# Loads of Wq and Wk ahead of x, with normalisation, turning and the split of Wv placed anew, in a routed attention block

**Profile.** How to read it: one execution, slowest core, us unless ns; L and a number is a source line. 1 busy time by engine, 2 the same in 40 slices (tenths; PEclk the granted TensorE clock), 3 DMA queues, 4 the chain that set the end, 5 groups by cost and what they waited for, 6 DMA issues and landing times.

```text
span 195.6 us, 2174 instructions; the slowest of 8 cores (193.2 to 195.6 us)
## 1 busy us (share of the span) xinstructions
PE 185.6 (95%) x836; PEld 151.0 (77%) x836; DVE 121.5 (62%) x202; ACT 68.6 (35%) x116; POOL 52.2 (27%) x48
## 2 busy tenths in 40 slices
PE   6968899959999999999999999999999999999993
PEld 6745788837888888888887888888888888888893
DVE  2488768994312234455696688999663699962241
ACT  5236544512233512321441666664221297000000
POOL 2457803950000000044340145440000078500000
PEclk9999699996999999999999999999999999999998
DMA  6999600000000000008994000192000101021111
GB/s 121 279 303 358 227 10 0 0 0 0 3 0 0 2 0 0 3 3 228 225 266 136 3 0 0 53 281 94 3 0 0 55 0 55 3 107 54 54 54 54
DMA packets 7434, 14.84 MB, mean 76 GB/s; under 512 B 1408, under 2 KB 1920, under 8 KB 7296
## 3 DMA queue, kind: packets, MB, share of 16 engines
q1 hardware_dynamic: 6272, 10.52, 17.0%
q0 software_dynamic: 1152, 4.19, 8.5%
HBM read 12.61 MB, written 2.10 MB: 75 GB/s over the span
## 4 chain that ended last, share of the span: by engine, by line
PE 83%; DVE 9%; DMA 3%; POOL 1%; SPq 1%; ACT 1%; issue 0%
PE ps L714 55%; PE ps L824 23%; DVE xn L473 6%; DMA xn<-x 3%; PE ps L739 2%; PE ps L778 2%; DVE st L464 1%; PE ps L726 1%; POOL rstd L305 1%; DVE h_lo L456 1%; POOL rstd L303 1%; PE ps L799 1%; PE ps L786 0%; PE ps L806 0%; PE ps L792 0%
## 5 line engine op out<-in xcount | busy, mean ns | idle before, releaser
L824 PE MATMUL ps<-V_hi,PT_hi 128*128 128x512 f32 (+1 forms) x72 | 26.6, 370 | 0.0
L824 PE MATMUL ps<-V_hi,PT_lo 128*128 128x512 f32 (+1 forms) x72 | 26.4, 366 | 0.0
L824 PE MATMUL ps<-V_lo,PT_hi 128*128 128x512 f32 (+1 forms) x72 | 26.4, 366 | 0.0
L714 PE MATMUL ps<-yT_hi,xnT_hi 128*128 128x512 f32 x64 | 25.3, 396 | 0.0
L714 PE MATMUL ps<-yT_hi,xnT_lo 128*128 128x512 f32 x64 | 25.2, 394 | 0.0
L714 PE MATMUL ps<-yT_lo,xnT_hi 128*128 128x512 f32 x64 | 25.2, 394 | 0.0
L328 POOL DMA_INDIRECT rows<-expert_table,expert x8 | 8.7, 1091 | 52.4 <-DVE expert L545 43.7
L341 POOL TENSOR_TENSOR total<-total,st_keys 128x512 f32<-128x512 f32 x12 | 18.1, 1506 | 8.9 <-ACT st_keys L404 8.2
L389 ACT ACTIVATE st_keys<-ps 128x512 f32<-128x512 f32 x16 | 9.6, 598 | 28.8 <-PE ps L714 27.7
L456 DVE TENSOR_TENSOR PT_lo<-st_keys,PT_hi 128x512 fp32r<-128x512 f32 x16 | 18.8, 1190 | 0.0
L824 PEld LDWEIGHTS ps<-V_hi,PT_lo 128*128 128x128 f32 x72 | 13.6, 189 | 2.3
(11 more groups left out here) (109 smaller groups left out, 368.1 us busy)
## 6 DMA issues: line engine op xcount, KB each, us to landing
xres<-x SPq DMA_DIRECT2D x1, 2048.0 KB, 10.4
out<-xres SPq DMA_DIRECT2D x7, 256.0 KB, 2.0
wk_raw<-Wk SPq DMA_DIRECT2D x4, 256.0 KB, 6.0
xn<-x SPq DMA_DIRECT2D x2, 512.0 KB, 7.3
w1g_raw<-W1g SPq DMA_DIRECT2D x4, 256.0 KB, 9.4
xn<-x SPq DMA_DIRECT2D x1, 1024.0 KB, 11.5
wv_raw<-WvT SPq DMA_DIRECT2D x1, 1024.0 KB, 11.6
wq_raw<-Wq SPq DMA_DIRECT2D x3, 256.0 KB, 6.7
```

What stands on the lines that cost most here:

```text
L714: mm = pe.matmul(dst, stat(a, k), mov(m, k), start=(k == 0 and s == 0), stop=(k == KC - 1 and s == 2))
L824: mm = pe.matmul(dst, PT[n][a][:, c, first:first + P], V[m][:, c, cols], start=(c == 0 and s == 0), stop=(c == NT - 1 and s == 2))
```

**Old kernel.**

| | before |
|---|---|
| median time, us (3 runs: 197.18 to 199.42) | 197.91 |
| time of the profiled execution, us | 197.41 |
| its span, slowest core (core 2), us | 195.6 |
| spans of the eight cores, us | 193.2 to 195.6 |
| TensorE busy, share of the span | 95% |
| VectorE / ScalarE / GpSimd busy | 62% / 35% / 27% |
| DMA: bytes moved, MB | 14.84 |
| mean granted TensorE clock, cores 0, 3, 6 / core 2 | 1.000 / 0.980 |

**Task.**

```python
xn = layernorm(x)                                    # per token, eps 1e-5
q, k, v = xn @ Wq.T, xn @ Wk.T, xn @ Wv.T
s = softmax(q @ k.T / sqrt(512)) @ v
routing = relu(xn @ W1 + b1) @ W2 + b2
gate = sigmoid(tanh(xn @ Wg1 + bg1) @ Wg2 + bg2)
top = argmax(softmax(routing * gate))                # one of 16 experts
g = silu(xn * expert_scales[top] + expert_biases[top])
out = x + s * g
```

**Patch.**

- The loads of Wq and Wk are issued whole ahead of x; the first piece of Wk is issued from ScalarE's queue instead of SyncE's.
- Ten warm-up matmuls instead of six.
- VectorE makes the moments of tiles 0 to 3 before it normalises any, and adds eps itself; the second half's moments and normalisation come one unit earlier.
- TensorE turns tiles 0 and 1 ahead of A's last group of products and tiles 2 and 3 behind it; tiles 4 to 7 are turned one unit later, after units 4 and 5, with ScalarE's and VectorE's parts.
- ScalarE splits W1's chunks around the parts of the turned tiles.
- GpSimd begins to split Wv only when all eight tiles are normalised.

```diff
-WARM_UP = 6
+WARM_UP = 10
...
                     sp.dma_start(wq_raw[:, k, LEFT], Wq[feat, LEFT]).then_inc(wq0_loaded, 16)
-                    sp.dma_start(wk_raw[:, k, :], Wk[feat, :]).then_inc(wk_loaded[k], 16)
...
             load_qk(0)
             load_qk(1)
+            load_qk(2)
+            load_qk(3)
             load_x(0, slice(0, 2))
-            load_qk(2)
             load_x(1, slice(2, 4))
-            load_qk(3)
...
             def invert_std(j):
                 a, b = PAIRS[j]
-                pool.wait_ge(moments_done, b)
-                pool.tensor_tensor(rstd[:, 0, a:b], mv[:, a:b, 1], epsc[:, 0, :], ALU.add).then_inc(var_eps, 1)
                 pool.wait_ge(var_eps, j + 1)
-                pool.tensor_tensor(rstd[:, 1, a:b], rstd[:, 0, a:b], epsc[:, 1, :], ALU.pow).then_inc(rstd_done, 1)
-
-            wk_lo_part(0)
-            wk_lo_part(1)
+                pool.tensor_tensor(rstd[:, 1, a:b], rstd[:, 0, a:b], epsc[:], ALU.pow).then_inc(rstd_done, 1)
+
+            for k in range(KC):
+                wk_lo_part(k)
             invert_std(0)
-            wk_lo_part(2)
             invert_std(1)
-            wk_lo_part(3)
...
             pool.wait_ge(wv_loaded, 16)
+            pool.wait_ge(normed, NT)
             pool.tensor_copy(wvT[0][:], wv_raw[:]).then_inc(wv_hi, 1)
...
+            act.dma_start(wk_raw[:, 0, :], Wk[0:P, :]).then_inc(wk_loaded[0], 16)
             act.wait_ge(wq0_loaded, 16)
...
-            xt_hi_part(0)
-            xt_hi_part(1)
             for c in range(HC):
-                if c == HC - 1:
+                act.wait_ge(w1g_loaded[c], 16)
+                split_hi(w1g[0][:, c], w1g_raw[:, c], w1_hi)
+                if c == 0:
+                    xt_hi_part(0)
+                    xt_hi_part(1)
+                if c == 2:
                     xt_hi_part(2)
                     xt_hi_part(3)
-                act.wait_ge(w1g_loaded[c], 16)
-                split_hi(w1g[0][:, c], w1g_raw[:, c], w1_hi)
...
-                if u == 3:
+                if u == 4:
                     xt_hi_part(4)
                     xt_hi_part(5)
-                if u == 4:
+                if u == 5:
                     xt_hi_part(6)
                     xt_hi_part(7)
...
-            def moments(a, b):
+            def moments(j):
+                a, b = PAIRS[j]
...
+                dve.wait_ge(moments_done, b)
+                dve.tensor_scalar(rstd[:, 0, a:b], mv[:, a:b, 1], EPS, None, ALU.add).then_inc(var_eps, 1)
...
-            wq_lo_part(0)
-            wq_lo_part(1)
+            for k in range(KC):
+                wq_lo_part(k)
             dve.wait_ge(x_loaded[0], 16)
-            moments(0, 2)
-            wq_lo_part(2)
+            moments(0)
+            dve.wait_ge(x_loaded[1], 16)
+            moments(1)
             apply_norm(0)
-            dve.wait_ge(x_loaded[1], 16)
-            moments(2, 4)
-            wq_lo_part(3)
             apply_norm(1)
...
+            dve.wait_ge(x_loaded[2], 16)
+            moments(2)
             for u in range(U):
                 unit(u)
...
                 if u == 0:
-                    dve.wait_ge(x_loaded[2], 16)
-                    moments(4, 6)
+                    moments(3)
+                    apply_norm(2)
                 if u == 1:
-                    moments(6, 8)
-                    apply_norm(2)
-                if u == 2:
                     apply_norm(3)
...
                 a_products(k, 0, 0)
-                if k >= KC - 2:
-                    turn_x(2 * (k - KC + 2))
-                    turn_x(2 * (k - KC + 2) + 1)
                 pe.wait_ge(q_lo, k + 1)
                 a_products(k, 1, 0)
+                if k == KC - 1:
+                    turn_x(0)
+                    turn_x(1)
                 pe.wait_ge(k_lo, k + 1)
                 a_products(k, 0, 1, last=(k == KC - 1))
+            turn_x(2)
+            turn_x(3)
...
-                if u == 3:
+                if u == 4:
                     turn_x(4)
                     turn_x(5)
-                if u == 4:
+                if u == 5:
                     turn_x(6)
                     turn_x(7)
```

More of the change, by code:

```diff
@@ L117, in routed_attention_block @@
         rstd = sb("rstd", [P, 2, NT], F32)
-        epsc = sb("epsc", [P, 2, 2], F32)
+        epsc = sb("epsc", [P, 2], F32)
         mq = sb("mq", [P, TH], F32)
@@ L284, in _ @@
                                pattern=[[-1, P]], channel_multiplier=1).then_inc(ident_ready, 1)
-            pool.memset(epsc[:, 0, :], EPS)
-            pool.memset(epsc[:, 1, :], -0.5).then_inc(consts_set, 1)
+            pool.memset(epsc[:], -0.5).then_inc(consts_set, 1)
             pool.wait_ge(consts_set, 1)
```

**After the run.** New time over old: 1.0685, so slower.

The changed kernel took 211.29 us (median of 10 executions, 210.48 to 212.63) against 198.08 us for the kernel before: ratio 1.0685, 95% interval 1.0637 to 1.0733, so 6.9% slower.

A forecast was written before the change was run, and what follows sets the result against it. TensorE was taken to bound the kernel. On core 2, -2.0 - 1.7 - 0.5 = -4.2 us; with some other core probably keeping one clock drop, the slowest gains about 3.9: 197.9 - 3.9 = 194.0 us, range 192.3 to 196.3.

The forecast's parts named there:

- the worst case that it named: Start 1.5 us later, a clock drop of 1.7 us in unit 0, VectorE's xT_lo parts slowed another 1 us: 198 us.
- the wait that was to go, -2.0 us: At 40 to 44 us: TensorE's 2.18 us wait for h_lo goes once Wv is split later, -2.0 us on every core.
- 6.84 us against 1.96 us: Normalising two tiles on VectorE: 6.84 us beside GpSimd's Wv split, 1.96 us beside a short GpSimd operation, read as contention.
- the start, -0.5 us: Before unit 0: last normalised tile near 20.2 us or up to 1 us later, last products at better clock; net -0.5 us.
- The drop to half clock at 44 to 48 us: Core 2's granted clock falls to 0.57 over 44 to 48 us; this core can get back 1.7 us.
- a drop to 0.50 as unit 0 began: At the start: TensorE idles before the first turning, so the clock may fall in unit 0 instead.
- -4.2 us: Sum on core 2: -2.0, -1.7 and -0.5 us; the slowest core improves by about 3.9 us.

The follow-up runs named there:

- the later half of the change made alone: In the kernel before, Wv split after the last normalised tile, second half of x normalised one unit earlier and turned one later: 196.33 us, ratio 0.9953.

**Why the prediction was wrong.**

**The main cause.** The measured loss is TensorE's granted clock of 0.81, held on all eight cores from about 13 to 174 us. In an execution in which two cores were spared, they took 191.5 and 191.7 us and the six held ones 208.0 to 208.8 us. The sum agrees: a unit of twelve matmuls took 3.15 us at 0.81 and 2.75 us at 1.00, and 0.40 of 3.15 us over the 151 us from the first unit (23.0 us) to the end of the hold is 19 us, less the wait for h_lo that the slower units hide (1.4 us at 1.00), so 18, near the 16 to 17 observed. The Trainium skill, "TensorE: Matmul & The Clock Gate", section "Seeing it yourself", describes a peak-current limiter that takes a whole die to 13/16 of the clock when three or more of its cores run dense matmuls. By that page every trace here would be at 0.81. The level agrees (0.81 is 13/16), the rest does not: in the later sets the kernel before ran its matmuls on eight cores with no core held in 22 of 44 executions, and the hold came by pairs of cores, not by die.

**Right in direction, on few executions: the changed work is faster at an equal clock.** The prediction was 194.0 us, from 197.9 us, with a range of 192.3 to 196.3. When the whole change was run again beside the kernel before, 3 of 4 executions had no held pair and took 194.50, 194.75 and 195.53 us, and the 3 of the kernel before 196.83, 197.19 and 198.05: ratio 0.9874, with an interval (0.9749 to 1.0) that just reaches no gain. Held, it took 210.0 to 212.3 us in a later set on another chip, and the kernel before 213.5 to 214.4. So the gain at an equal clock is about 2.4 us and not 3.9.

**The step that failed.** The prediction took full clock for granted apart from short drops. It wrote of the clock as something that falls to about half after TensorE has idled, and costs a core 1.7 us a time; the worst case that it named, with such a drop and two other losses, was 198 us. A clock that falls while TensorE is fully busy, on all cores, for 160 us, was in no term and no rival. All cores of the kernel before stood at 0.98 or more in the profile, so those rows did not show it; its executions of 217 us came later.

**Mis-sized: the wait that was to go, -2.0 us.** The prediction held that TensorE's wait of 2.18 us for h_lo, the low part of h that VectorE makes, goes once Wv is split behind the normalisation. The split still runs beside VectorE, now beside h_lo: h_lo took 3.15 us instead of 0.69, and TensorE waited 1.37 to 1.51 us on the cores of the change at full clock (1.53 us with the later half of the change made alone, which gave a ratio of 0.9953). So the term is -0.65 to -0.87 us. What decides it is the moment at which the split ends: on all cores of all profiled executions, every h_lo that a GpSimd instruction of the split lengthened was over 0.53 to 0.56 us after that instruction, whenever it had begun, and the second of the two tiles that the kernel before normalises beside the split was over 0.27 to 0.29 us after it. The prediction set their 6.84 us against 1.96 us for "the same two tiles"; those were two tiles of the first half, of the same size, so that contention is read rightly. The Trainium skill, "GPSIMD Engine Reference", section "Specifications", has GpSimd share its SBUF interfaces with VectorE, with contention for instructions with two SBUF inputs; h_lo is one, and the trace agrees with 3.15 against 0.69 us.

**Mis-sized the other way: the start, -0.5 us.** Unit 0 began at 22.25 to 24.21 us before and at 21.70 to 22.64 us with the change at full clock, 1.0 us earlier on the mean of the cores (1.6 us on cores 0 and 2). The prediction had the last normalised tile stay near 20.2 us or come later; it ended at 20.65 us on the mean before and at 19.80 us after. Unit 0 follows it by 2.45 us on seven cores before and on all eight after, so putting A's last products elsewhere in TensorE's order gained nothing there. Core 2 is the exception: it took 3.98 us before, with its clock at 0.50 from 21 to 23 us, and 2.44 us after. These are single executions: in a profile of the same kernel on the other chip the mean was 23.1 us, against 22.2 us here, so part of this gain may be the moment's.

**Right: the drop to half clock at 44 to 48 us goes.** Five of eight cores had it before (0.57 to 0.83 over these 4 us); with the change at full clock none had. One core, core 3, had a drop to 0.50 as unit 0 began instead, which the prediction had allowed for.

**Luck in the sum.** On core 2 the prediction added up to -4.2 us, and the span fell from 195.6 to 191.5 us, by 4.1 us. But the parts were -0.7 (the wait), -1.7 (the drop) and -1.6 us (the start) where it had -2.0, -1.7 and -0.5: two errors that cancel on this core, and not on core 0, which gained 2.6 us.

**What sets off the hold stays open.** The change did not bring a hold that was never there: in later sets the kernel before had it in 22 of 44 executions and the changed kernel in 7 of 11. In the first measurement the changed kernel had it in all executions and the kernel before in 2 of 10, and that contrast did not come back; on which chip that measurement ran is not on record. The longer warm-up alone did not do it (2 of 10 executions in the kernel before). Nor did a break spare the changed kernel: with a pause of up to 3.3 us for x put in ahead of 13 us, 4 of 9 executions had it. Six warm-ups in place of ten gave none in the 10 executions of two sets (in 6 of them TensorE then also idled until the second load of Wq) and 6 of 8 in a third, on another chip. Fourteen filler matmuls, which left TensorE without a break up to 23 us, gave 5 of 5, but 12 of 20 pairs of cores, where the kernel before beside them had 16 of 44. That TensorE's density in the first microseconds raises the chance is argued from this and from the moments of the fall (9 us with the filler, 13 us in the changed kernel), not shown; chip and moment count for at least as much, as the share of the kernel before went from 7 of 24 to 6 of 9 on one chip and was 9 of 11 on another.

**What to carry to other kernels.**

Look at the granted clock of every core before any row of waits: here a change that saves about 2.4 us reads as a loss of 13 us because of one held level, and a single set of executions, even with a tight interval, can show that level for one kernel and not for the other. When a verdict hangs on it, run the changed kernel itself again beside the one before, ahead of taking parts out. And moving a GpSimd job out of the way of one VectorE instruction only helps if the instruction it lands on has slack: here 6.8 us of Wv's split moved from the normalisation to h_lo and kept two thirds of the wait. Compare the moment at which the GpSimd job ends, and half a microsecond more, with the moment at which TensorE needs the result: that difference is what is left to wait.

**What the runs showed of the hardware.**

- A third level of TensorE's clock, 0.81, which begins and ends while TensorE is fully busy. It lasted 159 to 161 us on every held core of the profiled executions, whenever it began: 13.4 to 174.5 us (core 0, changed kernel), 9.8 to 169.7 us (core 1, filled start), 10.5 to 170.5 us (core 4, whole change on the other chip), 27.2 to 186.5 us (core 4, the same with 6 warm-ups).
- At 0.81 a unit of twelve matmuls took 3.15 us against 2.75 us at 1.00: 15% longer, and not 23% as the clock alone would make it.
- This level of 0.81 comes by pairs of cores (0 and 1, 2 and 3, 4 and 5, 6 and 7): in every execution whose cores were recorded, both cores of a pair were held or neither, and where any were, one to four pairs of the four.
- In the two profiles with some pairs spared, the held ones were those in which both cores had been busy at 2.4 GHz: a pair with gaps, or with a core at 1.2 GHz as the units began, was spared. It is no rule: in the whole change's profile at full clock, cores 0 and 1, and 4 to 7, had TensorE busy without a break from 2 to 16 us and kept 1.00, and in the first profile of the changed kernel cores 5 and 7 idled 0.8 and 0.9 us between 2 and 10 us and were held all the same.
- A VectorE instruction that met GpSimd's split of Wv ended shortly after GpSimd's instruction did, not in proportion to its own length: tensor_tensor h_lo (0.69 us alone) 0.53 to 0.56 us after it, though it took anything from 0.75 to 3.68 us by that, and the tensor_scalar of the normalisation 0.27 to 0.29 us after it.
